# A gated cross-attention and mixture-of-experts kernel: a shorter scale chain, nine early tiles, another prologue and another order in the last batch

## The chip, the cores and the metric

The kernel runs on one core of a Trainium2 chip. A core has a matrix engine (TensorE, PE in the rows; PEld is its weight load), a vector engine (VectorE, DVE), a scalar engine (ScalarE, ACT), GpSimd (POOL), and a queue engine that issues DMAs (SyncE, SP). Each works through its own list of instructions in order; they wait for each other by semaphores. The metric is the device time of one launch in microseconds (us), the median over runs.

## The reference

```python
# x: 8 x 512 x 256, ctx: 8 x 512 x 192, all float32
x = x + tanh(g_xattn) * attention(layernorm(x), ctx)       # 4 heads of 64
x = x + tanh(g_ffn)   * moe(layernorm(x))                  # 8 experts, the best 2 by router
# layernorm: (x - mean) / sqrt(var + 1e-5); the moe applies its own with 1e-6 on top
# attention: q = x Wq, k = ctx Wk, v = ctx Wv, softmax(q k / 8) v, then Wo, + bo
# moe: logits = ln(x) Wr; gates = softmax over the two best;
#      sum over those two experts e of gate_e * (gelu(ln(x) W1_e + b1_e) W2_e + b2_e)
```

## The kernel before

Every product that needs float32 accuracy is made of three float16 products (high x high, high x low, low x high): a high part is cast by ScalarE, the low part is the float32 value less the high part, made by VectorE or GpSimd. All products go through one helper, `products` (L1051).

**Attention.** A batch of 512 tokens has 16 units (4 token tiles x 4 heads). In unit u of a batch TensorE turns the probabilities of unit u (`turn`, four 128x128 transposes, L1134), makes the scores of unit u+2 (`scores`, two 128x512 products, L1051), and multiplies the turned probabilities of unit u-1 with the values (`weigh`, twelve products of 65 columns; eight with float32 probabilities in the last batch). VectorE takes the row maximum of the scores of unit u+2 (L1647) and the low part of the turned probabilities (L1512); ScalarE makes the exponentials of unit u+1 (L904) and the high part (L922). Four units make a token tile, which VectorE divides by its sums (`normalise`, L1655 and L1657); o_norm says in which units tiles 0 to 2 are done, tile 3 is done in unit 0 of the next batch.

**Side steps.** Beside this, batch b carries steps of other batches, each at the unit that `UNIT_OF` gives it: turning and projecting the attention output of batch b-1 (oT0, oT1, out0, out1), its second normalisation and router (zT0, zT1, logits, prefix), and the turned input and k, q, v of batch b+1 (xT0 to v1). `ROUTE` spreads the router's 12 short steps over VectorE's units; steps 0 to 4 find the best expert, 5 to 10 the second, 11 makes `hot16`, which TensorE's `prefix` step counts with small products; VectorE's `places` then makes the row numbers (five short instructions, the last a cast to slot_i, L1438). GpSimd sends the rows to a table in HBM with indirect DMAs (`scatter`, L728) only after that cast.

**GpSimd's list** in a batch: low part of the next context (L685), add of the bias to the residual (`residual`, L690), scaling of two pieces of W1 (L717, 2.8 us each), low parts of xT (L736), the scale of the second normalisation (`scale_of_z`, L699 to L708: seven linked instructions on 4 numbers a partition), low parts of W1 (L712), low parts of zT, the scale of the first normalisation of batch b+2, and the scatter. ScalarE applies the z scale in units 7 and 8 (`normalise_z`, L867), and zT0 stands after unit 9.

**Weights of the second layer (W2)** come in 16 pieces, each cast by ScalarE (`w2_high`, L897) and then reduced to its low part by VectorE (`w2_low`, L1547). Pieces 0 and 1 are done in batch 0 (`FIRST_W2`), the others in the last batch (batch 7, "eighth") by the tables `LAST_W2_HIGH` and `LAST_W2_LOW`. The last batch carries only side steps of batch 6.

**Prologue.** SyncE loads, VectorE makes the low parts of the projections (`split_projection`, L1362 and L1364), the statistics of batches 0 and 1 (`x_stats`, L1335 and L1340), TensorE makes k, xT, q and v of batch 0, and SyncE copies k (8 DMAs) and then q (4 DMAs) into the head layout (`place`, L557, arena<-arena). 110 dummy products (L1155) fill the time before the first real one.

**Expert stage.** 36 tiles of 256 rows: 7 early ones (`EARLY_TILES`), whose rows are all there before the last two batches are routed, 18 late, 7 mixed, 4 pairs of halves. In each round TensorE makes the hidden layer of tile j+1, turns the rows of tile j+2 (`rows_turn`, L1178) and makes the output of tile j. In early tiles ScalarE casts the hidden layer's high part (`SCALAR_HIGH`), in others VectorE does. VectorE computes the tables of tiles between rounds: `plan_mixed` (with its `plan`) before round 4, `plan_halves` before 5, `plan_late` before 6; SyncE waits for the third table value, for 8 pad writes and for all rows before it loads tile EARLY_TILES.

## Time and profile before

| | us |
|---|---|
| median of 3 runs | 765.27 |
| the three runs | 764.75, 765.27, 769.51 |
| the profiled execution | 769.73 |
| its span (first to last instruction) | 768.0 |
| TensorE busy in it | 711.1 (93%) |
| VectorE busy | 595.5 (78%) |
| ScalarE busy | 448.3 (58%) |
| GpSimd busy | 369.6 (48%) |
| prologue | 0 to 28 |
| batches 0 to 6 | 28 to 301 |
| batch 7 | 301 to 351 |
| expert stage, and what follows TensorE's last product | 351 to 759, 759 to 768 |

A timeline row reads: start, duration (us), engine, line, operation, output and input tiles, count, and in brackets how long that engine sat idle just before and what ended it. Rows of equal instructions are merged, so a merged duration holds small gaps. The profiled execution is 4.5 us above the median, and one of the three timed runs is as high.

### The profile page before, as it was taken

To read this page: it belongs to the slowest core of one execution; us is meant where nothing else is said; L and a number is where in the kernel's file an instruction comes from. 1 tells how busy PE (TensorE), PEld (TensorE's weight loads), DVE (VectorE), ACT (ScalarE), POOL (GpSimd) and SP (SyncE) were. 2 spreads that over 40 slices of the span, in tenths; PEclk is the share of its full clock that TensorE was granted. 3 is DMA by queue.
4 is the path that set the end of the run, shared out by engine and by line. 5 is a ranking of instruction groups with operands and counts; after the bars stand their busy time and mean duration, and the time that the engine had idled before them with its cause. 6 is when DMAs were issued, how large, how long until landed. Compare 5 with 4: busy or idle time off the path is not lost.

```text
span 768.0 us, 22695 instructions
## 1 busy us (share of the span) xinstructions
PE 711.1 (93%) x7218; PEld 597.3 (78%) x7219; DVE 595.5 (78%) x1431; ACT 448.3 (58%) x905; POOL 369.6 (48%) x337
## 2 busy tenths in 40 slices
PE   8798989898989897888999899998999999999995
PEld 6566776767676766787888788998998899989984
DVE  6787999889898988877578877767777677777763
ACT  3687889888888886777665343344433333333321
POOL 3586547878888887434336332231330433223323
PEclk9898999999999999988999999999999999999998
DMA  8653444645454545564336422454227423222313
GB/s 230 199 144 98 111 132 123 176 124 174 122 176 114 157 106 184 187 194 162 81 54 183 73 51 48 97 140 125 44 50 254 69 42 55 45 52 41 55 16 40
DMA packets 68720, 86.92 MB, mean 113 GB/s; under 512 B 7200, under 2 KB 61728, under 8 KB 68448
## 3 DMA queue, kind: packets, MB, share of 16 engines
q1 hardware_dynamic: 55120, 67.63, 30.4%
...
## 4 chain that ended last, share of the span: by engine, by line
PE 52%; POOL 16%; DVE 10%; issue 9%; ACT 8%; DMA 2%; DVEq 1%; ACTq 0%; POOLq 0%; SPq 0%
PE psum L1051 47%; POOL expert_rows L728 4%; POOL stage L717 3%; PE psum L1134 2%; ACT arena L904 2%; PE psum L1178 1%; POOL arena L685 1%; DVE arena L1547 1%; PE psum L1074 1%; POOL arena L736 1%; ACT arena L922 1%; DVE late L1701 1%; DMA out<-v_y,y_idx 1%; DVE v_z L1672 1%; DVE neg_max L1647 1%
## 5 line engine op out<-in xcount | busy, mean ns | idle before, releaser
L980 ACT ACTIVATE late<-psum,b_s 128x256 f32<-128x256 f32 (+1 forms) x320 | 124.9, 450 | 139.3 <-PE psum L1051 139.2
L1051 PE MATMUL psum<-arena,late 128*128 x1728 | 194.6, 273 | 1.0 <-DVE late L1701 0.6
L1051 PE MATMUL psum<-v_z,w_hi 128*128 128x256 f16 (+1 forms) x1248 | 186.9, 262 | 4.2 <-DVE v_z L1681 3.9
L1051 PEld LDWEIGHTS psum<-arena,late 128*128 128x128 f16 x1728 | 168.7, 98 | 21.2 <-issue 1.8
L1051 PE MATMUL psum<-v_z,w_lo 128*128 128x256 f16 x496 | 135.5, 273 | 0.0
L1051 PEld LDWEIGHTS psum<-v_z,w_hi 128*128 x1248 | 116.6, 98 | 17.4 <-issue 6.0
L798 POOL DMA_INDIRECT acc_rows<-v_y,y_idx x36 | 58.0, 1611 | 132.9 <-DVE v_y L1727 108.7
L798 POOL DMA_INDIRECT out<-v_y,y_idx x34 | 54.1, 1591 | 125.6 <-DVE v_y L1727 85.2
L1701 DVE TENSOR_TENSOR late<-late 128x512 f16<-128x512 f32 x144 | 98.5, 692 | 6.2 <-ACT late L993 2.1
L904 ACT ACTIVATE arena<-psum,neg_max 128x512 f32<-128x512 f32 x128 | 88.2, 690 | 11.8 <-DVE neg_max L1647 11.8
L1647 DVE TENSOR_REDUCE neg_max<-psum 128x1 f32<-128x512 f32 x128 | 87.1, 681 | 10.1 <-PE psum L1051 9.0
L1134 PE MATMUL psum<-ident,arena 128*128 128x128 f32 x512 | 83.2, 286 | 12.1 <-ACT arena L904 10.6
L1512 DVE TENSOR_TENSOR arena<-psum,arena 128x512 f16<-128x512 f32 x112 | 76.6, 684 | 16.0 <-ACT arena L922 15.5
L922 ACT ACTIVATE arena<-psum 128x512 f16<-128x512 f32 (+1 forms) x128 | 77.1, 602 | 7.6 <-PE psum L1134 7.4
L1051 PE MATMUL psum<-arena 128*128 128x512 f16 x256 | 78.9, 392 | 0.2 <-DMA arena<-arena 0.2
L908 ACT ACTIVATE v_z<-v_z 128x512 f16<-128x512 f32 x35 | 22.0, 630 | 91.0 <-DVE v_z L1672 91.0
L1699 DVE CAST late<-late 128x512 f16<-128x512 f32 x116 | 49.7, 428 | 28.7 <-ACT late L980 24.4
L1134 PEld LDWEIGHTS psum<-ident,arena 128*128 128x128 f32 x512 | 57.3, 145 | 17.5 <-ACT arena L904 12.5
L1051 PEld LDWEIGHTS psum<-v_z,w_lo 128*128 x496 | 48.7, 98 | 5.8
L1672 DVE TENSOR_SCALAR v_z<-psum,els_s,elb_s 128x256 f32<-128x256 f32 (+1 forms) x80 | 37.3, 513 | 16.9 <-issue 15.3
L1051 PEld LDWEIGHTS psum<-v_y,arena 128*128 128x128 f16 (+1 forms) x704 | 42.6, 120 | 9.4 <-issue 2.2
L717 POOL TENSOR_SCALAR stage<-stage 128x1024 f32<-128x1024 f32 x16 | 44.2, 2775 | 3.7 <-DMA stage<-in_w1T 3.0
...
## 6 DMA issues: line engine op xcount, KB each, us to landing
...
```

The costliest lines, as they stand in the source:

```text
L717: pool.tensor_scalar(stage[s][:, :], stage[s][:, :], W_SCALE, None, ALU.mult).then_inc(stage_scaled, 1)
L798: pool.indirect_dma_start(to, bass.IndirectOffsetOnAxis(ap=y_idx[par][:, s:s + 1], axis=0), y_out[par][:, s, :], None, compute_op=ALU.add) ...
L904: act.activation(prob[t], bank_s[t], ACT.Exp, bias=neg_max[:, t:t + 1]).then_inc(exp_done, 1)
L922: act.activation(pT[t] if final else pT_hi[t], bank_t[t], ACT.Copy).then_inc(pT_hi_done, 1)
L980: last = act.activation(hid[:, m, cols], bank_h[m][:, cols], ACT.Gelu, bias=b1_s[:, bass.ds(e * HC + 2 * m + i, 1)], scale=1.0 / W_SCALE)
L1051: last = pe.matmul(dst, a, b_, start=start and i == 0, stop=stop and i == len(pairs) - 1)
L1134: last = pe.transpose(bank_t[t][:, k * P:(k + 1) * P], prob[t][:, k * P:(k + 1) * P], ident[:, :])
L1512: v.tensor_tensor(pT_lo[t], bank_t[t], pT_hi[t], ALU.subtract).then_inc(pT_lo_done, 1)
L1647: v.tensor_reduce(neg_max[:, t:t + 1], bank_s[t], AX.X, ALU.max, negate=True).then_inc(max_done, 1)
L1672: last = v.tensor_scalar(z_aff[:, c, s * wide:(s + 1) * wide], bank[:, c * TILE + s * wide:c * TILE + (s + 1) * wide], els_s[:, col], elb_ ...
L1699: v.tensor_copy(h_hi[h][:, cols], hid[:, m, :]).then_inc(h_hi_done, 1)
L1701: v.tensor_tensor(h_lo[h][:, cols], hid[:, m, :], h_hi[h][:, cols], ALU.subtract).then_inc(h_lo_done, 1)
```

## The change

It consists of these edits.

- `scale_of_z`: 1/sqrt(var+1e-5) followed by 1/sqrt of the scaled variance plus 1e-6 becomes one power of an affine expression of var: two linked instructions where seven were. It also stands before the low parts of xT in GpSimd's list.
- `ROUTE`: steps 6 to 11 move into unit 13 (steps 4 to 7 before the low part, 8 to 11 after it); the prefix moves from unit 15 to 14, ScalarE's `gap` from 15 to 14, and the third normalisation from unit 14 to 13.
- Eighth batch: pieces 8, 9, 10 of W2 are cast in units 9, 10, 11 (were 11, 12, 13) and reduced in 10, 11, 12 (were 12, 13, 14); 11 is reduced in unit 14; piece 13's low part moves behind the fourth normalisation. Batch 0: pieces 0 and 1 in units 7 and 9 (were 13 and 14), the casts of W1 one unit later.
- Prologue: 24 dummy products after xT1 and 40 after v1; x_stats of batch 1 behind q1's low part; the split of Wo behind the first two row maxima; q is copied in two token ranges (the first 128 tokens first), and the first four units wait only for that range; GpSimd's residual of batch 0 behind the low part of the context.
- Nine early tiles instead of seven (16 late ones instead of 18, 25 full tiles as before). `plan` and its waits leave `plan_mixed` and `plan_halves`, so that five pieces of planning stand between rounds 3 to 8 instead of three between rounds 3 to 6.

```diff
-        "prefix": 15}
+        "prefix": 14}
-    AT = {..., "gap": 15, "o_norm": (5, 9, 14), "w1_first": (4, 5, 10, 11)}
+    AT = {..., "gap": 14, "o_norm": (5, 9, 13), "w1_first": (5, 6, 11, 12)}
-    LAST_W2_HIGH = {..., 11: (8,), 12: (9,), 13: (10,), 14: (11, 12)}
-    LAST_W2_LOW = {..., 12: (8,), 13: (9,), 14: (10, 11)}
-    FIRST_W2 = {13: 0, 14: 1}
+    LAST_W2_HIGH = {..., 9: (8,), 10: (9,), 11: (10,), 14: (11, 12)}
+    LAST_W2_LOW = {..., 10: (8,), 11: (9,), 12: (10,), 14: (11,)}
+    FIRST_W2 = {7: 0, 9: 1}
-    ROUTE = {(12, 3): (0, 1, 2, 3), (13, 0): (4, 5), (13, 1): (6, 7), (14, 0): (8, 9), (14, 1): (10, 11)}
+    ROUTE = {(12, 3): (0, 1, 2, 3), (13, 0): (4, 5, 6, 7), (13, 1): (8, 9, 10, 11)}
...
-            place(FIRST, "q", 0)
+            place_first_q()
...
-                link(z_step, c + 1, pool.tensor_scalar(rs[:, 2, :], var, LN_EPS, None, ALU.add))
-                link(z_step, c + 2, pool.tensor_tensor(rs[:, 3, :], rs[:, 2, :], half[:, :], ALU.pow))
...
-                link(z_step, c + 7, pool.tensor_tensor(rs[:, 7, :], rs[:, 3, :], rs[:, 6, :], ALU.mult))
+                link(z_step, c + 1, pool.tensor_scalar(rs[:, 2, :], var, 1.0 + LN2_EPS, LN_EPS * LN2_EPS, ALU.mult, ALU.add))
+                link(z_step, c + 2, pool.tensor_tensor(rs[:, 7, :], rs[:, 2, :], half[:, :], ALU.pow))
...
-            pool.wait_ge(gates_done, 1)
-            residual(0)
...
+                    if b == 0:
+                        pool.wait_ge(gates_done, 1)
+                        residual(0)
...
+                if step.name == "xT1":
+                    fill(FILL_X)
+            fill(FILL_Q)
...
+            w2_low(PROBS - 1)
             rows_scale(1, 1, expert_of(1))
```

VectorE's list at the end of an ordinary batch, unit 14 and the start of unit 15 (neg_max is the row maximum, hot is hot16, p_inv and late the normalisation), in the kernel before:

```order
L1647 TENSOR_REDUCE neg_max<-psum 128x1
L1395 TENSOR_TENSOR tmp<-tmp,code 128x32
L1399 TENSOR_REDUCE top<-tmp 128x4
L1512 TENSOR_TENSOR arena<-psum,arena 128x512
L1401 TENSOR_TENSOR hots<-code,top 128x32
L1422 TENSOR_TENSOR hot<-hots 128x32
L1423 TENSOR_TENSOR top<-top 128x4
L1655 RECIPROCAL p_inv<-psum 128x4
L1657 TENSOR_TENSOR late<-psum,p_inv 128x256
L1647 TENSOR_REDUCE neg_max<-psum 128x1
L1512 TENSOR_TENSOR arena<-psum,arena 128x512
```

Routing steps 8 to 11 and the normalisation lie around the low part of unit 14. After the change, from the low part of unit 13 to that of unit 14 (v_z is the low part of v1):

```order
L1531 TENSOR_TENSOR arena<-psum,arena 128x512
L1414 TENSOR_TENSOR tmp<-tmp,code 128x32
L1418 TENSOR_REDUCE top<-tmp 128x4
L1420 TENSOR_TENSOR hots<-code,top 128x32
L1441 TENSOR_TENSOR hot<-hots 128x32
L1442 TENSOR_TENSOR top<-top 128x4
L1669 RECIPROCAL p_inv<-psum 128x4
L1671 TENSOR_TENSOR late<-psum,p_inv 128x256
L1482 SCALAR_TENSOR_TENSOR v_z<-psum,v_z 128x8x64
L1661 TENSOR_REDUCE neg_max<-psum 128x1
L1531 TENSOR_TENSOR arena<-psum,arena 128x512
```

The second half of the routing and the normalisation now stand ahead of v1's low part and of the row maximum of unit 14 (the row before the last).

VectorE's list in batch 0 around units 7 to 9 after the change (L1565 is w2_low, L1354 the statistics, L1484 the low part of q0 or q1):

```order
L1661 TENSOR_REDUCE neg_max<-psum 128x1
L1531 TENSOR_TENSOR arena<-psum,arena 128x512
L1565 SCALAR_TENSOR_TENSOR arena<-late,arena 128x1024
L1354 BN_STATS stats<-arena 128x6
L1484 SCALAR_TENSOR_TENSOR arena<-psum,arena 128x512
L1661 TENSOR_REDUCE neg_max<-psum 128x1
L1531 TENSOR_TENSOR arena<-psum,arena 128x512
```

The third row was not there before; it now stands ahead of q0's low part and of the row maximum that unit 8 takes.

GpSimd's list at the start of batch 2 after the change (L695 is the context's low part, L700 the residual, L722 and L717 the W1 pieces, L709 to L712 the z scale, L741 the low parts of xT):

```order
L695 TENSOR_TENSOR arena<-arena 96x1024
L700 TENSOR_TENSOR late<-late,tanh_bo 128x1024
L722 TENSOR_SCALAR stage<-stage 128x1024 x2
L709 TENSOR_TENSOR rs<-mv,minus 128x4
L710 TENSOR_SCALAR rs<-mv 128x4
L711 TENSOR_TENSOR rs<-rs,half 128x4
L712 TENSOR_TENSOR rs<-rs 128x4
L741 TENSOR_TENSOR arena<-rows_r,arena 128x512 x2
L717 TENSOR_TENSOR w_lo<-stage,w_hi 128x1024 x2
```

The z scale has four rows where it had nine, and stands ahead of the xT rows instead of behind them. In batch 0 the row L700 stands in the same way behind L695; before, the residual stood in front of it.

## Rows read from the trace of the kernel before

**Rows 1.** Stages; columns: stretch, then busy us of PE, PEld, DVE, ACT, POOL, clock, DMA.
```profile
70.00:75.00 5.00, 5.00 (x49) 4.46 (x48) 3.82 (x6) 3.09 (x6) 4.92 (x3) 0.67 0.00 0
184.00:223.00 39.00, 36.01 (x424) 27.18 (x425) 34.51 (x87) 33.86 (x64) 31.74 (x32) 1.00 0.52 147
301.00:351.00 50.00, 38.74 (x300) 34.87 (x301) 41.82 (x94) 34.35 (x57) 20.35 (x22) 0.85 0.56 176
351.00:759.00 408.00, 400.60 (x3858) 359.83 (x3856) 298.68 (x728) 168.16 (x397) 131.80 (x94) 1.00 0.37 80
```
**Rows 2.** Prologue, timeline: q products, q1's low part, Wo's split, first scores, first exponential.
```profile
15.12 4.44 PE L1051 MATMUL psum<-arena,wqo 128*128 128x512 f16 x12 [1.88 <-DVE arena L1472]
20.22 0.69 DVE L1465 SCALAR_TENSOR_TENSOR arena<-psum,arena 128x512 f16<-128x512 f32 x1 [1.13 <-ACT arena L856]
25.02 2.45 POOL L690 TENSOR_TENSOR late<-late,tanh_bo 128x1024 f32<-128x1024 f32 x1 [4.46 <-DVE tanh_bo L1490]
25.31 2.71 DVE L1364 SCALAR_TENSOR_TENSOR wqo<-stage,wqo 128x512 f16<-128x512 f32 x1
25.40 1.81 PE L1051 MATMUL psum<-arena 128*128 128x512 f16 x4 [0.24 <-DMA arena<-arena]
28.73 1.28 ACT L904 ACTIVATE arena<-psum,neg_max 128x512 f32<-128x512 f32 x2 [3.97 <-DVE neg_max L1647]
```
**Rows 3.** Batch 0, chain of waits in order of time (start, us, what).
```profile
32.30 2.13 POOL arena L685
52.29 2.78 POOL stage L717
```
**Rows 4.** Batch 0, timeline: GpSimd's W1 low parts; waits at the batch's end.
```profile
42.27 4.20 POOL L712 TENSOR_TENSOR w_lo<-stage,w_hi 128x1024 f16<-128x1024 f32 x2
60.20 1.04 ACT L897 ACTIVATE arena<-late 128x1024 f16<-128x1024 f32 x1
61.27 1.23 DVE L1547 SCALAR_TENSOR_TENSOR arena<-late,arena 128x1024 f16<-128x1024 f32 x1 [2.08 <-ACT arena L897]
61.87 0.66 PE L1134 MATMUL psum<-ident,arena 128*128 128x128 f32 x4 [1.07 <-ACT arena L904]
67.23 0.84 PE L1051 MATMUL psum<-v_z,arena 128*128 128x65 f16 x12 [1.29 <-DVE arena L1512]
```
**Rows 5.** An ordinary batch, timeline: TensorE's prefix and oT0; q0, xT lows, z scale's end.
```profile
220.26 0.17 PE L1051 MATMUL psum<-hot,before 128*128 128x8 f16 x1 [0.77 <-DVE hot L1422]
224.72 0.63 PE L1074 MATMUL psum<-ident,late 128*128 128x128 f32 x4 [0.88 <-DVE late L1657]
235.16 2.26 POOL L736 TENSOR_TENSOR arena<-rows_r,arena 128x512 f16<-128x512 f32 x2
239.23 1.46 PE L1051 MATMUL psum<-arena,wqo 128*128 128x512 f16 x6
242.29 1.09 ACT L867 ACTIVATE rows_b<-late,rs 128x256 f32<-128x256 f32 x2 [0.88 <-POOL rs L707]
```
**Rows 6.** Batch 7, timeline: its start, the z scale, its end.
```profile
299.98 2.63 DVE L1438 CAST slot_i<-slot_f 128x8 int32<-128x8 f32 x1
300.22 2.35 POOL L690 TENSOR_TENSOR late<-late,tanh_bo 128x1024 f32<-128x1024 f32 x1
303.90 0.63 PE L1074 MATMUL psum<-ident,late 128*128 128x128 f32 x4 [3.13 <-DVE late L1657]
319.43 0.34 POOL L702 TENSOR_TENSOR rs<-rs 128x4 f32<-128x4 f32 x1 [0.18 <-POOL rs L701]
323.64 1.09 ACT L867 ACTIVATE rows_b<-late,rs 128x256 f32<-128x256 f32 x2 [2.02 <-POOL rs L707]
325.36 0.66 PE L1134 MATMUL psum<-ident,arena 128*128 128x128 f32 x4 [2.35 <-ACT arena L904]
349.82 1.94 PE L1074 MATMUL psum<-ident,late 128*128 128x128 f32 x8 [3.13 <-DVE late L1657]
```
**Rows 7.** Expert stage, timeline: TensorE turns the rows of tile 7.
```profile
425.38 0.63 PE L1178 MATMUL psum<-ident,rows_r 128*128 128x128 f32 x4 [2.16 <-issue]
```

77 lines of the change are left out of this document (46 added, 31 removed).

## The prediction, made before the changed kernel was run

> **What bounds the kernel now.** I read the stages first, then TensorE's waits in each, then the queue that ends each wait. From 351 to 759 TensorE is busy for 400.6 of 408.0 us [rows 1]: the expert stage is bound by its products, and nothing but its few waits can be won there. An ordinary batch takes 39.0 us with TensorE busy for 36.0 of it; the other 3 us are short waits, on VectorE or on ScalarE behind it. Batch 7 is another matter: 50.0 us with TensorE busy for 38.7, at a mean granted clock of 0.85 [rows 1]. The clock has two levels, 1.2 and 2.4 GHz, so a mean of 0.85 is 0.15 x 2 x 50 = 15 us at the lower. The stretch 70 to 75 shows the same after batch 0 (0.67). The places that matter are therefore the prologue, the two ends of batch 0, both ends and the middle of batch 7, and one wait among the expert tiles.
>
> **Prologue.** The q products wait 1.88 us for their input and then run at the lower level: 12 of 512 columns in 4.44 us [rows 2]. The full level is what the unhurried stages show, 6 such products in 1.46 us or less [rows 5], so 12 take about 2.8. With 24 dummy products in the gap I expect the full level: q1's low part, done at 20.91, comes 1.8 us earlier. The q copies can then be issued at about 19.2, right behind those of k, and the first scores, which waited for them until 25.40, need only half of the issues. Four short router steps and the statistics still stand ahead of them on VectorE; I take the scores at 24.1, that is -1.3. The larger part lies behind: VectorE's split of Wo took 2.71 us, because GpSimd's residual (2.45 us, from 25.02) ran beside it, and only then came the row maxima; the exponential waited until 28.73 [rows 2]. With the split behind the two maxima and the residual moved, the exponential can start when ScalarE has normalised batch 1's input, near 25.3: -3.4. The first units at full clock give about 0.5 more. Term: -3.9; bounds 0 (something else holds ScalarE) and -4.5.
>
> **Batch 0.** The chain of waits runs through GpSimd from 32.30, the context's low part, to the last scaling of W1, which ends at 55.07 [rows 3]. The residual (2.45 us) now lies in it. With a start 4 us earlier the chain still ends 1.5 us earlier, so TensorE loses at most the rest there, and the W1 cast has moved one unit back as well; I count it at nothing and keep +1.5 for the range. At the end of the batch three waits of TensorE, the first 1.07 and the last 1.29 us, come from W2 pieces 0 and 1 standing among ScalarE's and VectorE's work (VectorE sat 2.08 us idle for the cast and then took 1.23) [rows 4]; about 3.7 us go, and with them the lower clock behind 67.23, which the stretch 70 to 75 shows: some 5.5 us at half speed, 2.5 given back. The same pieces now fall in units 7 and 9. There ScalarE casts piece 0 only after q0's high part, so VectorE stops for it ahead of the row maximum that unit 8 takes: 1.04 for the cast, 1.23 for the low part, about one more for what is late behind them, less a slack of half a unit. I price unit 7 at +2.4 and unit 9, where no side step precedes, at +1.6. GpSimd makes W1's low parts (4.20 us from 42.27) in those very units [rows 4], and a VectorE instruction with two SBUF inputs beside GpSimd's residual took 2.71 us where q1's low part, as many columns from PSUM, took 0.69 [rows 2]; that is in the 2.4 in part only. Term: -3.7 - 2.5 + 4.0 = -2.2; bounds +2 and -6.
>
> The Trainium skill, "GPSIMD Engine Reference", section 1, Specifications, gives GpSimd's SBUF interfaces as shared with VectorE, with contention for VectorE instructions that have two SBUF inputs; w2_low is one. By that rule alone both low parts wait for whole GpSimd instructions and the term would be about +1; it is the third case below.
>
> **Ordinary batches (1 to 6).** TensorE waits 0.77 us for hot16 and 0.88 us for normalisation 3 [rows 5]. VectorE has no gap between unit 13 and that normalisation, and the change only permutes its list: the same instructions stand ahead of normalisation 3, so oT0 starts at the same time, give or take the 0.2 us that the now unbroken chain of short steps costs. The prefix wait does not go: hot16 is ready 1.3 us earlier, but it is asked for one unit (1.6 us) earlier. The low parts of xT move behind the z scale: they ended at 237.42 and q0 wanted them at 239.23 [rows 5]; now they wait for the statistics and two links and end near 239.9, a wait of 0.7. Against it the z scale is there 4.6 us earlier and ScalarE's 0.88 us wait is gone. Term: 6 x (+0.2) = +1; bounds -3 and +4.
>
> **Batch 7.** At its start the cast to slot_i, 0.17 us elsewhere, took 2.63 because GpSimd's residual ran (300.22, 2.35 us), and oT0 waited 3.13 us [rows 6]. The prefix one unit earlier puts this cast ahead of the residual; an ordinary 0.7 to 0.9 of wait stays: -2.4. In the middle the z scale had reached its fourth instruction at 319.43 and was used at 323.64; the new chain ends where the fourth stood, 3.9 us earlier. ScalarE waited 2.02 and TensorE 2.35 us for it [rows 6]: -2.0, as ScalarE's other work is then next. At the end the routing is finished before W2's pieces, and normalisation 3 no longer stands behind piece 13's low part (1.23) and the places: of 3.13 us [rows 6] I leave 1.8, and the waits for rows and hot16 ahead of it shrink too: -3.0 together. Eight transposes took 1.94 us there, where four take 0.63 in an ordinary batch [rows 5, 6]; over the batch's 15 us at the lower level, of which the waits fill more than half, I take -5.0. Against this ScalarE gets three casts (1.04 each by batch 0's [rows 4]) into units 9 to 11, beside zT0 and zT1: +2.5. Term: -2.4 - 2.0 - 3.0 - 5.0 + 2.5 = -9.9; bounds -5 and -12.
>
> **Expert stage.** TensorE waited 2.16 us to turn tile 7 [rows 7], because its rows are loaded only after the third table, the pad writes and all scatters. That point is now tile 9, two rounds of 10.8 us later, so it goes, with about 0.5 of waits for tables in the rounds around it; the hidden layers of tiles 7 and 8 move from VectorE (78% busy) to ScalarE, which is busy for 168 of 408 us [rows 1]. The loops do two tiles less by register, which no row prices. Term: -2.4; bounds 0 and -3.5.
>
> **Sum.** -3.9 - 2.2 + 1.0 - 9.9 - 2.4 = -17.4, from 769.73: 752.3. The median of before is 765.27, 4.5 lower. One stall that this change removes is a coincidence of two engines (2.4 us, with some 1.6 of lower clock behind it): if runs near 765 lack it, they gain that much less, and end at the same 752; if they have it, at 748. I forecast **752.0 us**.
>
> **Rivals.**
> 1. Forecast, 747 to 757: chance 0.55.
> 2. The gain in batch 7 is half of what I think, since ScalarE with the three casts becomes what ends each wait. For it: zT0's and zT1's four casts stand in the same two units. Against: ScalarE is busy for only 34.4 of 50 us. 765.3 - 17.4 + 4 + 5 = about 757 to 758: 0.16.
> 3. W2's low parts in units 7 and 9 wait for GpSimd's W1 instructions and the lower clock follows there: +3 for the waits, +2.5 for the clock, 757.5; with rival 2's loss up to 762. For it: the 2.71 us row. Against: part of the prologue's lead covers it. 0.14.
> 4. The change does not do what it says for the clock: the dummy products leave q at the lower level and the waits of batch 7 only move. Then -3 (exponential), -4, -2.4 and the rest as priced: 762 to 766. 0.10.
> 5. Slower: the reordered list at units 13 to 15 lets TensorE idle twice within a unit in every ordinary batch (for hot16 and then for unit 14's low part), and it falls to the lower level, as it did behind batch 0's waits of 1.07 and 1.29. A stretch like that costs 2.8 us and the waits about 1.5: six times 4.3 = 26, so 778. It decides from 2.2 us per batch on. Against: waits of 0.77 and 0.88 left the clock at 1.00 [rows 1, 5]. 0.05.
>
> **How the numbers follow.** Range 745 to 761: it holds the forecast, rival 2, most of rival 3 and the lower bounds of the terms. About what a measurement of this kernel can tell from no change is 1%, 7.7 us. Faster by over 1% (below 757.6): case 1, half of cases 2 and 3: 0.74. Within 1%: the other halves and case 4: 0.21. Slower: 0.05.
>
> **What would show each step.** First exponential near 25.3 and q products at 0.22 us each; no wait above 0.5 us in units 13 to 15 of batch 0, but one of about 1 to 2.5 before unit 10's transposes; ordinary batches still 39.0 +- 0.4 long with a prefix wait near 0.9; slot_i's cast at 0.17 throughout; no wait of ScalarE on the z scale; batch 7 at about 40 us with a clock above 0.95; no wait of 2 us at tile 9. Wrong would be: an ordinary batch that differs by over 1 us either way, or a batch 7 above 45 us.

## The result, and the profile after

| | before | after |
|---|---|---|
| median of the runs | 770.43 us (8 runs, 764.75 to 776.99) | 760.42 us (8 runs, 760.06 to 764.26) |
| profiled execution | 769.73 us, span 768.0 | 760.34 us, span 758.6 |
| mean granted clock | 0.974 | 0.992 |

The ratio is 0.988, with a 95% interval of 0.986 to 0.990: the change makes the kernel faster by 1.2%. Forecast were 752.0 us and 17.4 us less than the profiled execution of before; measured are 9.4 less. Three runs had given 765.27 for the kernel before; the eight, which include these three, give 770.43, so its own level moves by more than half of what is in question. 760.42 lies near the upper end of the range of 745 to 761, but the gain is little more than half of the one forecast. From here on lengths are therefore taken between fixed marks inside each profiled execution: the first exponential, then TensorE's transposes of oT0 that begin the late part of each batch, and TensorE's end. A batch's stretch runs from its predecessor's oT0 to its own.

| from, to (us) | before | after | difference | forecast |
|---|---|---|---|---|
| start, first exponential | 28.73 | 27.27 | -1.46 | -3.4 |
| to batch 0's oT0 | 40.90 | 41.69 | +0.79 | -2.2 - 0.5 |
| batches 1 to 5 | 193.85 | 195.23 | +1.4 | +1.0 |
| batch 6 (with the head of batch 7) | 40.42 | 37.83 | -2.6 | -2.4 + 0.2 |
| batch 7 | 45.92 | 40.30 | -5.6 | -7.5 |
| expert stage, to TensorE's end | 409.27 | 407.01 | -2.3 | -2.4 |
| behind it | 8.9 | 9.3 | +0.4 | 0 |

(The prediction's -3.9 for the prologue is split here: -3.4 to the first exponential, -0.5 for the first units of batch 0. oT0 of a batch is turned in the next one, so the collision at the head of batch 7 is in the row of batch 6.) What is missing is the prologue and batch 0: -6.1 forecast, -0.7 measured, 5.4 of the 8 us. Another 1.9 are missing in batch 7.

The stages after, in the columns of [rows 1]:

```profile
70.00:75.00 5.00, 5.00 (x61) 4.43 (x60) 4.27 (x8) 4.29 (x9) 4.92 (x3) 1.00 0.02 5
184.00:223.00 39.00, 35.46 (x422) 26.64 (x422) 34.70 (x86) 33.59 (x64) 29.76 (x26) 1.00 0.52 147
300.00:342.00 42.00, 36.47 (x313) 32.27 (x312) 38.60 (x92) 35.70 (x59) 22.10 (x19) 0.95 0.68 211
342.00:750.00 408.00, 401.22 (x3862) 360.58 (x3862) 298.02 (x725) 172.77 (x406) 131.18 (x89) 1.00 0.39 81
```

Behind batch 0 the clock is at its upper level, where it was 0.67, and in batch 7 it is 0.95 for 0.85. In these stretches the clock does what the change was to do for it, and still batch 0 is no shorter. The prologue after, timeline, against [rows 2]:

```profile
16.41 2.75 PE L1059 MATMUL psum<-arena,wqo 128*128 128x512 f16 x12 [0.66 <-DVE arena L1491]
19.83 0.69 DVE L1484 SCALAR_TENSOR_TENSOR arena<-psum,arena 128x512 f16<-128x512 f32 x1 [0.60 <-ACT arena L862]
20.62 5.47 SPq L567 DMA_DIRECT2D arena<-arena  x8
25.92 1.02 PE L1059 MATMUL psum<-arena 128*128 128x512 f16 x4 [0.76 <-DMA arena<-arena]
27.27 1.28 ACT L910 ACTIVATE arena<-psum,neg_max 128x512 f32<-128x512 f32 x2 [0.61 <-DVE neg_max L1661]
28.20 0.69 DVE L1383 SCALAR_TENSOR_TENSOR wqo<-stage,wqo 128x512 f16<-128x512 f32 x1
```

The q products run at 0.23 us each (4.44 us before, 2.75 now), Wo's split takes 0.69 for 2.71, and the exponential follows the first scores by 1.35 us for 3.33. Yet the scores start at 25.92, 0.5 later than before: they wait for the copy of q, whose first issue is at 20.62. Batch 0 after:

```profile
31.14 2.13 POOL L695 TENSOR_TENSOR arena<-arena 96x1024 f16<-96x1024 f32 x1 [6.58 <-ACT arena L838]
33.23 2.37 POOL L700 TENSOR_TENSOR late<-late,tanh_bo 128x1024 f32<-128x1024 f32 x1
43.43 4.22 POOL L717 TENSOR_TENSOR w_lo<-stage,w_hi 128x1024 f16<-128x1024 f32 x2
45.59 1.05 ACT L903 ACTIVATE arena<-late 128x1024 f16<-128x1024 f32 x1
46.67 2.05 DVE L1565 SCALAR_TENSOR_TENSOR arena<-late,arena 128x1024 f16<-128x1024 f32 x1 [1.35 <-ACT arena L903]
49.58 0.67 DVE L1661 TENSOR_REDUCE neg_max<-psum 128x1 f32<-128x512 f32 x1
50.99 0.52 PE L1059 MATMUL psum<-v_z,arena 128*128 128x65 f16 x12 [2.11 <-DVE arena L1531]
```

GpSimd's residual (33.23) stands in the chain behind the context's low part. In unit 7 VectorE sits idle 1.35 us for ScalarE's cast of the W2 piece, then needs 2.05 us for the low part, since GpSimd's W1 low parts run beside it until 47.65; TensorE loses 2.11. A wait of 0.61 follows while VectorE still works off that delay, and one of 0.97 behind the second piece; the run with the pieces moved back (w2_back) has none of the three.

An ordinary batch, batch 7 and the wait before its prefix, against [rows 5, 6]:

```profile
199.09 2.27 POOL L741 TENSOR_TENSOR arena<-rows_r,arena 128x512 f16<-128x512 f32 x2
201.51 1.46 PE L1059 MATMUL psum<-arena,wqo 128*128 128x512 f16 x6 [0.75 <-POOL arena L741]
218.78 0.17 PE L1059 MATMUL psum<-hot,before 128*128 128x8 f16 x1 [0.80 <-DVE hot L1441]
299.23 0.28 DVE L1457 CAST slot_i<-slot_f 128x8 int32<-128x8 f32 x1
302.02 0.63 PE L1082 MATMUL psum<-ident,late 128*128 128x128 f32 x4
335.41 0.17 PE L1059 MATMUL psum<-hot,before 128*128 128x8 f16 x1 [2.53 <-DVE hot L1441]
```

The collision is gone (0.28 for 2.63, and no wait for 3.13 before oT0). New are a wait of 0.75 before q0 in each ordinary batch, and one of 2.53 before batch 7's prefix, which had 0.91. At tile 9 nothing waits, so [rows 7] has no counterpart.

### The profile page after: what moved, and what is told of

Read it like the earlier page. It is cut to its first block, busy times and chain, and to the rows that moved or that the text cites. A ratio compares the mean times of both kernels' runs of the same rounds, so it can differ in the third digit from the quotient of the medians.

```text
span 758.6 us, 22693 instructions
## 1 busy us (share of the span) xinstructions
PE 705.3 (93%) x7282; PEld 593.1 (78%) x7283; DVE 590.3 (78%) x1423; ACT 451.9 (60%) x913; POOL 359.1 (47%) x297
## 4 chain that ended last, share of the span: by engine, by line
PE 51%; DVE 16%; ACT 9%; issue 9%; POOL 7%; DMA 5%; DVEq 1%; SPq 0%; ACTq 0%; POOLq 0%
PE psum L1059 46%; DVE neg_max L1661 3%; DVE arena L1531 2%; POOL arena L741 2%; ACT arena L910 2%; DMA rows_r<-expert_rows 2%; ACT arena L928 2%; PE psum L1082 2%; PE psum L1195 1%; PE psum L1145 1%; POOL expert_rows L733 1%; DMA acc_rows<-v_y,y_idx 1%; DVE arena L1565 1%; DMA out<-v_y,y_idx 1%; DVEq L387 1%
## 5 line engine op out<-in xcount | busy, mean ns | idle before, releaser
L804 POOL DMA_INDIRECT acc_rows<-v_y,y_idx x40 | 65.1, 1627 | 148.1 <-DVE v_y L1742 124.1
L804 POOL DMA_INDIRECT out<-v_y,y_idx x30 | 47.5, 1585 | 111.4 <-DVE v_y L1742 67.3
L1145 PE MATMUL psum<-ident,arena 128*128 128x128 f32 x512 | 80.7, 280 | 6.3 <-ACT arena L910 6.1
L1059 PE MATMUL psum<-arena 128*128 128x512 f16 x256 | 76.0, 379 | 0.8 <-DMA arena<-arena 0.8
L1714 DVE CAST late<-late 128x512 f16<-128x512 f32 x108 | 46.4, 430 | 24.6 <-ACT late L986 20.3
L1145 PEld LDWEIGHTS psum<-ident,arena 128*128 128x128 f32 x512 | 55.2, 141 | 9.8 <-ACT arena L910 6.9
L1059 PEld LDWEIGHTS psum<-v_y,arena 128*128 128x128 f16 (+1 forms) x704 | 40.8, 118 | 12.7 <-DVE arena L1531 6.6
L722 POOL TENSOR_SCALAR stage<-stage 128x1024 f32<-128x1024 f32 x16 | 44.7, 2802 | 4.2 <-DMA stage<-in_w1T 3.6
```

The costliest lines, as they stand in the source:

```text
L722: pool.tensor_scalar(stage[s][:, :], stage[s][:, :], W_SCALE, None, ALU.mult).then_inc(stage_scaled, 1)
L804: pool.indirect_dma_start(to, bass.IndirectOffsetOnAxis(ap=y_idx[par][:, s:s + 1], axis=0), y_out[par][:, s, :], None, compute_op=ALU.add) ...
L1059: last = pe.matmul(dst, a, b_, start=start and i == 0, stop=stop and i == len(pairs) - 1)
L1145: last = pe.transpose(bank_t[t][:, k * P:(k + 1) * P], prob[t][:, k * P:(k + 1) * P], ident[:, :])
L1714: v.tensor_copy(h_hi[h][:, cols], hid[:, m, :]).then_inc(h_hi_done, 1)
```

## The experiments

Seventeen kernels ran, each beside the kernel before. Labels that begin with `b_` are the kernel before with one or two parts of the change; the others are the changed kernel with parts undone or, in best_c, moved further. "To exponential" is counted from TensorE's transposes of the input (12.20 before, 13.33 after), as these come between 12.07 and 14.15 in different executions with nothing to show for it in the code.

| run | ratio to before, 95% | to exponential | batch 0 | batch 2 | batch 6 | batch 7 | experts |
|---|---|---|---|---|---|---|---|
| before | 1 | 16.53 | 40.90 | 37.84 | 40.42 | 45.92 | 409.3 |
| after | 0.988 (0.986, 0.990) | 13.94 | 41.69 | 39.05 | 37.83 | 40.30 | 407.0 |
| w2_back | 0.991 (0.988, 0.994) | 13.75 | 43.75 | 39.05 | 37.83 | 41.56 | 407.2 |
| res_front | 0.985 (0.980, 0.989) | 13.74 | 40.79 | 39.06 | 37.84 | 41.55 | 407.0 |
| w2_res | 0.986 (0.982, 0.990) | 13.48 | 40.14 | 39.05 | 37.83 | 40.31 | 405.9 |
| one_copy | 0.988 (0.983, 0.992) | 14.52 | 41.39 | 39.07 | 37.84 | 40.41 | 406.1 |
| no_fill | 0.985 (0.981, 0.989) | 13.28 | 41.65 | 39.06 | 37.85 | 40.31 | 405.9 |
| z_behind | 0.980 (0.978, 0.981) | 13.61 | 42.46 | 38.16 | 36.93 | 40.30 | 406.9 |
| res_z | 0.981 (0.978, 0.983) | 13.45 | 40.68 | 38.16 | 36.93 | 41.53 | 406.7 |
| best_a | 0.978 (0.975, 0.980) | 13.69 | 40.39 | 38.14 | 36.92 | 41.53 | 407.6 |
| best_c | 0.982 (0.978, 0.985) | 13.56 | 40.43 | 38.16 | 36.93 | 40.29 | 407.2 |
| best_d | 0.981 (0.978, 0.985) | 14.73 | 40.84 | 38.14 | 36.93 | 40.36 | 405.6 |
| b_pro | 0.997 (0.995, 0.999) | 13.43 | 43.20 | 37.85 | 40.45 | 47.25 | 410.0 |
| b_pro2 | 0.997 (0.994, 0.999) | 13.59 | 41.15 | 37.84 | 40.41 | 44.29 | 409.6 |
| b_res | 1.003 (1.000, 1.006) | 13.80 | 42.21 | 37.87 | 40.45 | 47.12 | 409.6 |
| b_route | 0.994 (0.991, 0.997) | 16.53 | 40.34 | 38.30 | 37.54 | 43.93 | 412.1 |
| b_last | 0.991 (0.988, 0.994) | 14.84 | 43.37 | 38.30 | 37.55 | 43.72 | 413.1 |
| b_tiles | 0.997 (0.995, 0.999) | 16.71 | 41.20 | 37.84 | 40.41 | 44.30 | 406.8 |
| b_z | 0.992 (0.989, 0.995) | 16.72 | 40.69 | 37.76 | 39.42 | 42.16 | 413.5 |

How far a column may be trusted can be read from kernels whose code is the same there. Batches 2 and 6 repeat to 0.05 us from kernel to kernel of one kind. Batch 0 moves by 1.1 (41.39 to 42.46 in after, one_copy, no_fill and z_behind, where only the prologue or a later batch differs), batch 7 by 1.3 in the changed kernels and 3 in the old ones (44.29 to 47.25), each with the clock, and the expert stage by 2 to 4.

### The early W2 pieces and the residual

```diff
-        FIRST_W2 = {7: 0, 9: 1}
+        FIRST_W2 = {13: 0, 14: 1}
```


> The changed kernel with the two early W2 pieces of the first batch back in units 13 and 14 (everything else as changed). Theory (the pieces in units 7 and 9 are what eats the lead that the prologue gives): the tenth exponential of the batch, which starts at 50.28 in the changed kernel behind the wait [2.03 <-DVE neg_max], starts 2 to 3 us earlier, at 47.5 to 48.3, and the weighing wait of 2.11 on VectorE's low piece is gone; at the batch's end waits of about 1.1 to 2 us each come back on TensorE, so that the turn of oT0, 68.96 now, lands between 68 and 69.5 and the whole is 759.5 to 761. Rival A (the pieces buy nothing at the end, they only cost): no waits come back, oT0 at 66 to 67, the whole 757.5 to 758.5. Rival B (something else than the pieces delays units 7 to 10): the tenth exponential stays at 50, oT0 later than 70, the whole 761.5 to 763.

w2_back: the wait of 2.11 is gone and the exponential that started at 50.28 starts at 48.17, as the theory said; but the end then costs more than the theory had (oT0 at 70.11, not 68 to 69.5), and the median is 763.05:

```profile
45.37 2.43 SPq L527 DMA_DIRECT2D stage<-in_w1T  x2
47.91 8.59 SPq L556 DMA_DIRECT2D arena<-arena  x12
60.78 0.59 PE L1059 MATMUL psum<-arena 128*128 128x512 f16 x2 [2.04 <-DMA arena<-arena]
65.39 0.54 PE L1059 MATMUL psum<-v_z,arena 128*128 128x65 f16 x12 [2.75 <-DVE arena L1531]
```

The new wait of 2.04 is on the copy of batch 1's k and q. In SyncE's queue these copies stand behind the reload of W1's stage, which waits for GpSimd's low part of W1. With the pieces at the end GpSimd's chain so holds TensorE through SyncE's queue. The changed kernel itself has no wait for these copies. Part of the 2.1 us that batch 0 gets longer is clock: 0.65 between 25 and 35 and 0.86 between 60 and 70 here, 1.00 in the changed kernel.

```diff
+            pool.wait_ge(gates_done, 1)
+            residual(0)
             def batch(b, par):
...
-                    if b == 0:
-                        pool.wait_ge(gates_done, 1)
-                        residual(0)
```


> The changed kernel with GpSimd's residual of batch 0 back in front of the batch loop, so ahead of the low half of the next context. Theory (the residual in the chain costs GpSimd 1.2 us ahead of W1's scaling, the low halves of xT and the low half of W1): the W1 scaling starts at 34.5 instead of 35.69, the low half of xT ends at 42.3 instead of 43.47, TensorE's wait of 0.39 before q0 goes, the low half of W1 ends at 46.5 instead of 47.65 so that VectorE's first W2 low piece takes 1.2 to 1.4 instead of 2.05; oT0 at 67.5 to 68.3 instead of 68.96 and the whole 759.3 to 760. Rival (the batch is set by other waits, or the residual in front now collides with VectorE's split of Wo and delays the second row maximum): the turn of oT0 stays within 0.3 of 68.96, the whole 760.1 to 760.8.

res_front: batch 0 is 0.9 shorter (40.79; oT0 at 67.52) and the median 759.55: the theory's numbers, with an interval that overlaps that of the changed kernel. 0.9 is less than the 1.1 by which this stretch moves; what shows the effect is the rows. W1's low parts now end at 45.68, before VectorE's W2 piece starts, which takes 1.23 for 2.05, and the wait of 2.11 is 1.28:

```profile
43.55 2.13 POOL L717 TENSOR_TENSOR w_lo<-stage,w_hi 128x1024 f16<-128x1024 f32 x1 [0.39 <-ACT w_hi L943]
46.06 1.23 DVE L1564 SCALAR_TENSOR_TENSOR arena<-late,arena 128x1024 f16<-128x1024 f32 x1 [0.80 <-ACT arena L902]
49.55 0.52 PE L1058 MATMUL psum<-v_z,arena 128*128 128x65 f16 x12 [1.28 <-DVE arena L1530]
```

The changed kernel's wait of 0.39 before q0, for the low part of xT, is gone too. Of the changed kernels, the six with the residual in front take 40.14 to 40.84 for batch 0, the five with it in the chain 41.39 to 43.75.

> Both of the two edits: the W2 pieces back in units 13 and 14 and the residual of batch 0 in front. Theory (each costs what its own run says and they do not overlap, as the pieces' price is the queue of VectorE and the residual's that of GpSimd): the sum of the two gains over the changed kernel within 0.5 us, 758.5 to 760.5. Rival (the residual's price is only paid through the pieces, by the shared time of VectorE's subtraction and GpSimd's): equal to the run with the pieces back alone within 0.3 us.

w2_res: batch 0 in 40.14, oT0 at 66.53, 758.70. SyncE's queue in this run, and TensorE's longest wait at the batch's end:

```profile
42.72 2.85 SPq L527 DMA_DIRECT2D stage<-in_w1T  x2
45.67 8.87 SPq L556 DMA_DIRECT2D arena<-arena  x12
61.90 0.84 PE L1058 MATMUL psum<-v_z,arena 128*128 128x65 f16 x12 [1.39 <-DVE arena L1530]
```

Reload and copies are 2.2 to 2.7 us earlier than with the pieces alone moved back, and the wait for them is gone. So the two prices do not add: moving the pieces back costs 2.1 us with the residual in the chain, and with it in front gives 0.65 (0.3 in the later pair res_z and best_a), which is within the 1.1 that batch 0 moves by. Once GpSimd is on time the place of the pieces hardly matters.

```diff
+                    if b == 0:
+                        pool.wait_ge(gates_done, 1)
+                        residual(0)
```


> The kernel before with GpSimd's residual of batch 0 (one instruction of 2.4 us) inside the batch loop behind the context's low half, nothing else. Theory (this position is one of the two things that took the prologue's lead back: GpSimd stands idle where the residual was, and everything behind the context's low half comes 1.2 to 2.4 us later: W1's scaling, xT's low half, W1's low half, SyncE's reload of W1 and behind it in its queue the copies of q and k for batch 1): TensorE waits before q0, 2 to 2.5 us longer, and batch 0 is 1 to 2.5 us longer (turn of oT0 at 70.6 to 72.1 for 69.63); the whole 1 to 2.5 us above before. Rival (GpSimd has slack there): the turn of oT0 within 0.4 of 69.63.

b_res: in the kernel before, batch 0 gets longer by 1.3 (42.21), and the median is 0.3% higher. The wait that grows is not the one before q0, as the theory had it, but one at 56.07 (1.97, before 1.05), where the exponential stands behind ScalarE's cast of a W1 piece and this cast waits 1.12 for GpSimd's scaling. The turn of oT0 came at 68.49 and not at 70.6 or later, because the start was earlier: with the residual away Wo's split took 0.69, without being put behind the row maxima.

### The prologue

> The kernel before with the new prologue alone (the two fills, the copy of the first q in two ranges, Wo's split behind the two row maxima, the statistics of the second batch behind q1, the late wait for Wo). GpSimd's residual stays in front and the early W2 pieces stay in units 13 and 14. Theory (the prologue is worth what it was forecast to be once nothing in batch 0 takes it back): first exponential at 26.3 to 27.3, the turn of oT0 at 66.5 to 67.5 where the kernel before has 69.63, from there as before; the whole 2 to 3 us below the kernel before's runs beside it. Rival (the lead is lost in batch 0 whatever stands there, as batch 0 is bound by GpSimd's chain from the context's low half on, which starts at the same time): the turn of oT0 at 69 to 70, the whole within 1 us of before.

b_pro has the edits of the prologue without the residual's move and the W2 pieces'. From the transposes to the first exponential it takes 13.43 for 16.53, but batch 0 takes 43.20, oT0 is turned at 69.22, as the rival said, and only 0.3% is left. ScalarE's W1 pieces stand in units 10 and 11 there, before GpSimd has scaled them:

```profile
50.82 2.77 POOL L728 TENSOR_SCALAR stage<-stage 128x1024 f32<-128x1024 f32 x1 [1.96 <-DMA stage<-in_w1T]
53.63 1.06 ACT L949 ACTIVATE w_hi<-stage 128x1024 f16<-128x1024 f32 x1 [1.12 <-POOL stage L728]
55.31 0.66 PE L1148 MATMUL psum<-ident,arena 128*128 128x128 f32 x4 [1.98 <-ACT arena L915]
```

```diff
-    AT = {..., "w1_first": (4, 5, 10, 11)}
+    AT = {..., "w1_first": (5, 6, 11, 12)}
```


> The run of the prologue alone once more, with ScalarE's W1 pieces of the first batch in units 5, 6, 11 and 12 in place of 4, 5, 10 and 11. Theory (with the earlier start ScalarE stands at W1's third and fourth piece before GpSimd has scaled it, and holds the exponential behind it): TensorE's wait of 1.98 on ScalarE in unit 10, at 55.31, falls under 1, and the stretch from the first exponential to the turn of oT0, 43.20 with the old units, falls to 40.1 to 41.3; the whole 2 to 3.5 us below the runs of before. Rival (the lower clock of that run between 50 and 70 was the cost): the stretch stays at 42.5 or more unless the clock is at the upper level there.

b_pro2: the wait falls to 0.74 and batch 0 to 41.15: the theory, at the edge of its numbers. oT0 is at 67.74 where before has 69.63, but the median gains no more than 0.3% (767.31).

```diff
-            place_first_q()
+            place(FIRST, "q", 0)
...
-                        pe.wait_ge(q_first_placed, Q_DMAS)
```


> The changed kernel with the copy of the first q in one range of tokens, four issues, instead of two ranges, eight issues. Theory (the four issues behind the first range hold SyncE back and the split moves no arrival forward): the first scores start at 25.2 to 25.9 (25.92 now), the context's load is issued at 23.7 instead of 26.22 and W1's at 26.5 instead of 28.93, ScalarE's wait of 0.64 on the context is gone, oT0 0.5 to 1.5 us earlier than 68.96, the whole 759 to 760. Rival (the smaller first range does land earlier): first scores at 26.5 to 27, the context's load earlier too, the whole 760.3 to 761.

```profile
25.95 1.83 PE L1059 MATMUL psum<-arena 128*128 128x512 f16 x4 [0.94 <-DMA arena<-arena]
```

one_copy: 12.79 us from the transposes to these scores, where the three other kernels of the same series and the changed kernel have 12.13 to 12.59. So four copies of 128 KB each land 0.2 to 0.7 us behind four of 32 KB each: the split is worth that little, the queue time it costs in SyncE as little, and the whole is equal (760.13). Neither theory gets its full number. The Trainium skill, "DMA: Bandwidth & Descriptors", section "Anatomy of one DMA — SWDGE (gpsimd) path", puts the fixed cost of a transfer that GpSimd issues at about 2.0 us, most of it the receipt of the write and not its bytes. These copies are issued by SyncE, and the trace has a like number for them: 2.1 us in the median from issue to landing for the eight smaller copies of the changed kernel (1.9 to 3.2), and 2.4 for those of 128 KB.

```diff
-        WARMING, FILL_X, FILL_Q = 110, 24, 40
+        WARMING, FILL_X, FILL_Q = 110, 0, 0
```


> The changed kernel without the two fills of TensorE in the prologue. Theory (the fills keep the clock at its upper level and cost no wait of their own): q's products run at the lower clock (1.4 us longer for 12 products), the copy of q lands about 1 us later and the first exponential starts at 27.8 to 28.5; the units behind it run at the lower clock to about 34 and batch 0's turn of oT0 lands at 70 to 71 (68.96 in the changed kernel), the whole 761.5 to 762.5. Rival (the clock of the prologue costs nothing as the copy's landing and ScalarE's and VectorE's work set the pace): first exponential within 0.5 of 27.3, the whole 760 to 761.

```profile
15.53 2.75 PE L1059 MATMUL psum<-arena,wqo 128*128 128x512 f16 x12 [1.82 <-DVE arena L1491]
24.16 1.87 PE L1059 MATMUL psum<-arena 128*128 128x512 f16 x4
```

no_fill: the theory falls here. With no fill and the same idle time ahead of them (1.82), q's products ran at the upper level all the same, and the whole is no slower (759.04).

> The fastest so far (residual in front, early W2 pieces in 13 and 14, z scale behind xT's low halves) without the two fills. Theory (the fills only raise the chance that q's products run at the upper clock and put the 40 products of 2.4 us in TensorE's queue where it waits anyhow; they are worth at most 1 us): from the first transposes of x to the first exponential 13.2 to 14.0 us, with the fills 13.7; the whole 754 to 756. Rival (they are worth their clock): the q products at the lower clock, 1.4 to 1.8 us more to the first exponential, the units behind it at the lower clock too, the whole 756.5 to 758.

best_d is the same edit on another base: here q's products were at the lower level (14.73 to the exponential), as the rival said, and the whole is 755.7 for 754.8, as the theory said. Over all profiles without fills, the time from the x transposes to the first v product was 5.45 to 5.5 us in three and 7.0 to 7.4 in five; with fills it was 5.5 to 5.7 in all eleven. The fills do what they are for, but what they avoid is a loss of 1.6 us in some executions.

### The z scale

```diff
-                if b > 0:
-                    scale_of_z(b - 1)
                 for step in steps_of(b):
                     if step.kind == "xT":
                         turned_low(step)
+                if b > 0:
+                    scale_of_z(b - 1)
```


> The changed kernel with GpSimd's short z scale back behind the two low halves of xT (it stays short). Theory (what is left of the z scale's move in the ordinary batches is the wait of 0.75 before the first q product on xT's low half, paid in each of six batches against a wait of ScalarE on the z scale that the short chain has removed anyhow): the wait before q0 falls to 0.1 or less, the stretch of batch 2, 39.05 in the changed kernel and 37.84 before, falls to about 38 and that of the others by 0.2 to 0.8; the whole 756 to 759. Rival A (each ordinary batch is set by a ring of other waits, prefix and weighing, which give back what this one frees): every stretch stays within 0.1 of 39.04 and the whole within 0.7 of the changed kernel. Rival B (the z scale becomes late for ScalarE's normalisation of z): a new wait of 0.4 or more on ScalarE's z normalisation, stretches of 39.3 to 39.6, the whole 762 to 764.

z_behind, the largest effect found: 755.82 us, 4.6 us below the changed kernel, and a ratio of 0.980, whose interval (0.978 to 0.981) lies clear of the changed kernel's (0.986 to 0.990). Every batch from 1 to 6 is 0.9 shorter (38.13 to 38.20, and 36.93), a little more than the theory had. GpSimd and TensorE at the place where the changed kernel waits 0.75:

```profile
194.87 2.27 POOL L741 TENSOR_TENSOR arena<-rows_r,arena 128x512 f16<-128x512 f32 x2
197.10 0.19 POOL L709 TENSOR_TENSOR rs<-mv,minus 128x4 f32<-128x4 f32 x1
199.11 4.22 POOL L717 TENSOR_TENSOR w_lo<-stage,w_hi 128x1024 f16<-128x1024 f32 x2
199.16 1.46 PE L1059 MATMUL psum<-arena,wqo 128*128 128x512 f16 x6
```

And in the changed kernel, where GpSimd first idles for z's statistics and then makes the scale while the low parts stand behind:

```profile
197.08 0.20 POOL L709 TENSOR_TENSOR rs<-mv,minus 128x4 f32<-128x4 f32 x1 [0.72 <-DVE mv L1371]
197.72 1.04 POOL L711 TENSOR_TENSOR rs<-rs,half 128x4 f32<-128x4 f32 x1 [0.18 <-POOL rs L710]
```

```diff
-                link(z_step, c + 1, pool.tensor_scalar(rs[:, 2, :], var, LN_EPS, None, ALU.add))
...
+                link(z_step, c + 1, pool.tensor_scalar(rs[:, 2, :], var, 1.0 + LN2_EPS, LN_EPS * LN2_EPS, ALU.mult, ALU.add))
+                link(z_step, c + 2, pool.tensor_tensor(rs[:, 7, :], rs[:, 2, :], half[:, :], ALU.pow))
```


> The kernel before with the short z scale in its old place, behind xT's low halves, nothing else. Theory (the chain's length costs each ordinary batch 0.7 us, and the eighth the wait of 2.35 on ScalarE with the exponential behind z's normalisation): the stretches of batches 3 to 5 fall from 38.8 to 39.0 to 38.1 to 38.3, the stretch of batch 7 from 45.92 to 42.5 to 44; the whole 4 to 7 us below the runs of before. Rival (in the kernel before the ordinary batches are set by the routing's place in units 13 and 14, so the short chain frees nothing): the stretches stay at 38.8 or over, only batch 7 moves, the whole within 2.5 us of before.

b_z, the short chain alone, in its old place: batches 3, 4 and 5 take 37.89, 37.77 and 38.07 (39.01, 38.78 and 38.76 before), batch 7 takes 42.16, and the ratio is 0.992: the theory, with stretches a little below its numbers. Batch 2 takes 37.76 for 37.84: there the long chain had cost nothing. The gain in batches 1 to 7 is 9.0 us by the stretches (1.3 of it is lower clock in batch 1 of before); 4.2 of it are not in the time, as the expert stage of this profile has a late row load and lower clock behind it (0.67 between 590 and 595):

```profile
588.56 0.66 PE L1173 MATMUL psum<-ident,rows_r 128*128 128x128 f32 x4 [2.29 <-DMA rows_r<-expert_rows]
```

### Batch 7 and the expert stage

```diff
-        ..., "prefix": 15}
+        ..., "prefix": 14}
...
-        ..., "gap": 15, ..., "o_norm": (5, 9, 14), ...
+        ..., "gap": 14, ..., "o_norm": (5, 9, 13), ...
...
-        ROUTE = {(12, 3): (0, 1, 2, 3), (13, 0): (4, 5), (13, 1): (6, 7), (14, 0): (8, 9), (14, 1): (10, 11)}
+        ROUTE = {(12, 3): (0, 1, 2, 3), (13, 0): (4, 5, 6, 7), (13, 1): (8, 9, 10, 11)}
```


> The kernel before with only the routing's second half in units 12 and 13, the prefix in 14 and the third normalisation and the gap one unit earlier. Theory (the collision of VectorE's slot cast with GpSimd's residual at the head of each batch is what the routing's move removes, for 2.6 us once, in the eighth batch's head where the residual falls beside the cast): the stretch from batch 6's to batch 7's turn of oT0 falls from 40.42 to 37.8 to 38.0, and batch 7's own stretch, 45.92, by 0 to 2 us; the whole 2.5 to 5 us below the runs of before. Rival (the W2 order made that room, as VectorE's and ScalarE's W2 pieces stand in the same units): the stretch stays at 40 or over and the whole is within 1 us of before or above it, as the prefix now waits for the routing in unit 14.

b_route: the theory, with batch 6's stretch a little below its numbers (37.54 for 37.8 to 38.0), batch 7's 43.93, ratio 0.994. The routing alone removes the collision, and batches 3 to 5 stay (38.99, 38.79, 38.77), while batch 2 gets 0.46 longer (38.30). The wait before batch 7's prefix is already 2.73 here.

> The kernel before with the routing, the prefix, the third normalisation and the gap moved as in the run of these alone, and the eighth batch's order of W2 pieces as changed (the last low piece behind the batch too); the z scale stays long, seven tiles, old prologue. Theory (the order of the W2 pieces removes the waits at the batch's end and with them part of the lower clock, and the z scale gives nothing in this batch): the stretch of batch 7, 45.92 before and 43.93 with the routing alone, falls to 40.3 to 41.6 as in the changed kernel; the whole 6 to 9 us below the runs of before. Rival (the z scale was worth the 2.0 us that the forecast gives it): batch 7 at 42.3 to 43.5, with a wait of ScalarE on the z scale or of TensorE behind zT0, the whole 4 to 6 us below.

b_last: the order of the W2 pieces on top of that brings 0.2 us (43.72, just above the rival's 43.5), and the rival was right. By the rows it is an exchange: the last wait, 2.13 before the turn of oT0 in b_route, is gone, and waits of 0.55 and 1.05 on ScalarE are new. What is left in batch 7 is the z scale's wait:

```profile
320.87 0.66 PE L1134 MATMUL psum<-ident,arena 128*128 128x128 f32 x4 [2.35 <-ACT arena L904]
336.48 0.17 PE L1051 MATMUL psum<-hot,before 128*128 128x8 f16 x1 [2.79 <-DVE hot L1422]
```

> The kernel before with nine early tiles in place of seven and the planning of the slots spread over the tiles 4 to 7, nothing else. Theory (the wait of 2.16 before tile 7 goes and the clock holds): the expert stage from the eighth batch's turn of oT0 to TensorE's end falls from 409.27 to 406.5 to 407.3, batches as before, the whole 2 to 3 us below the runs of before. Rival (planning only moves, two more tiles on the early path wait for the tables elsewhere): the stage stays at 408.8 or over, with a new wait of 1.5 or more between tiles 4 and 9.

b_tiles: the expert stage in 406.80, the theory's number. Every run with seven early tiles has a wait at tile 7, of 1.7 (b_route) to 2.8 (b_last), and none with nine has one at tile 9. In b_route and b_last the clock also fell behind it, to 0.66 and 0.71 for 5 us, so nine tiles are worth up to 1.7 us more there than b_tiles alone shows.

### Combinations

> The changed kernel with the residual of batch 0 in front and the z scale behind xT's low halves, the early W2 pieces left in units 7 and 9. Theory (the residual is worth 0.9 us and the z scale's place 4.5 to 5.5, and they add up; the W2 pieces' place is worth 0.65 at most once GpSimd runs earlier): from the first exponential to the turn of oT0 40.8 (41.69 in the changed kernel, 40.4 with the pieces back), ordinary stretches 38.1 to 38.2, the whole 754.3 to 755.8. Rival (the pieces in units 7 and 9 take the residual's gain with them when the batch behind runs faster): 41.7 or more there, the whole 755.8 to 757.

> A try for the fastest: the changed kernel with the residual of batch 0 in front, the early W2 pieces back in units 13 and 14 and the z scale behind xT's low halves. Theory (the gains of the single runs add up): turn of oT0 at 66.5, ordinary stretches as in the run with the z scale behind alone, the whole that run's gain below 758.7, so 755 to 758. Rival: the ordinary stretches do not move, the whole 758 to 759.5.

res_z and best_a both land at 754.8 us; the intervals of their ratios, 0.981 and 0.978, overlap. Against the changed kernel that is 5.6 us less. res_z needs two moves of code, both of them back to where the kernel before had them.

```diff
-    LAST_W2_LOW = {..., 10: (8,), 11: (9,), 12: (10,), 14: (11,)}
+    LAST_W2_LOW = {..., 10: (8,), 11: (9,), 14: (10, 11)}
```


> The fastest so far with the eighth batch's low W2 piece of unit 12 moved into unit 14, behind the routing. Theory (this piece, 2.0 us at 325.88 in the run with the z scale behind, stands in VectorE's queue ahead of the routing's chain that the prefix waits for): TensorE's wait before the prefix falls from 2.4 to 2.5 to under 0.9, the stretch of batch 7 from 40.3 to 41.5 to 38.5 to 40; the whole 753 to 754. Rival (the piece's 1.2 to 2 us come back in unit 14 in front of the last products and of the rows' scaling): the stretch of batch 7 and what follows up to tile 0 unchanged within 0.5, the whole 754.5 to 755.5 or more.

best_c: the wait before the prefix falls to 1.26 (2.3 in best_a, 2.4 to 2.8 in most others), and the prefix stands 1.1 us nearer to the transposes that waited 1.06 before it. So that low piece makes 1.1 us of the wait, and the rest of it has another cause, which no run names. The same time comes back as a wait of 1.73 before the turn of oT0, and the whole is 755.78: the rival.

```profile
326.89 0.17 PE L1058 MATMUL psum<-hot,before 128*128 128x8 f16 x1 [1.26 <-DVE hot L1440]
334.93 1.94 PE L1081 MATMUL psum<-ident,late 128*128 128x128 f32 x8 [1.73 <-DVE late L1670]
```

## Why the prediction was right or wrong, step by step

**Prologue (-3.4; measured -1.5): partly wrong.** The step that failed is that the first scores "need only half of the issues". They do not: before, the copy of q had four issues behind the eight of k, and the first range has four again, about 0.6 us each. The fourth starts at 22.55, and these copies took 1.9 to 3.2 us to land. So the scores came 5.4 us behind q1's low part, where the sum had 5.0 and before had 4.5. The rest held: q products at the upper level (-1.5 to q1's low part for -1.8), and from the scores to the exponential -2.0 for -2.1. The last 1.1 us are a later arrival of the input in this execution, which is in no code. That the q products gained their 1.7 us is in part luck of the comparison: three of the eight kernels without fills have them at the upper level too.

**Batch 0 (-2.2 and -0.5; measured +0.8): wrong, and the largest miss.** TensorE's waits of over 0.25 us in it add up to 8.5 us, where they were 7.4. Three steps failed.

- The residual in the chain of [rows 3] ("I count it at nothing", with 1.5 as its bound). It costs 0.9 (res_front) to 1.8 (res_z against z_behind, of which some is clock), and 1.3 in the kernel before. The chain was read as one that TensorE merely meets at its end. The runs show three places on the way: GpSimd's W1 low parts, which in the changed kernel come late enough to run beside VectorE's W2 piece (0.8 us); ScalarE's cast of W1 (b_res); and SyncE's reload of W1, behind which the next k and q are copied (w2_back).
- The waits at the end. Of the 3.7 us that were to go, 2.7 went; 0.33 and 0.75 are left. The +4.0 in the middle was nearer: 2.11 + 0.61 + 0.97 = 3.7, and 1.28 + 0.61 + 0.97 = 2.9 with the residual in front.
- The clock's -2.5. The clock does fall behind the waits at the end: ten of the thirteen kernels with the pieces in units 13 and 14 show 0.50 to 0.77 in some 5 us between 60 and 75, and none of the six with the pieces in units 7 and 9. But little of it is in this stretch. By themselves the waits would make the stretch 1.0 longer, and it is 0.8 longer, so the clock gave back about 0.2, an estimate from the difference; and w2_res, at 0.83 between 60 and 70, is 0.65 us faster than res_front at 1.00. A part of the lower clock of [rows 1] lies in batch 1, which took 39.46 in that execution and 37.74 to 38.23 in four others with the same code there.

The whole exchange of the end for the middle was credited with 2.2; with the residual out of the way it is 0.3 to 0.65 the other way, no more than this stretch moves by.

VectorE's first W2 low part took 2.05 beside GpSimd's two-input instruction and 1.23 without it; it waits no longer than the GpSimd instruction that runs, here to 47.65, and loses 0.8 us. The second took 1.22, with no such instruction beside it. The Trainium skill's "GPSIMD Engine Reference", section 1, names this contention for VectorE instructions with two SBUF inputs; the first row agrees. Of the "both low parts" that the prediction let wait by it, one did.

**Ordinary batches (+0.2 each; measured +0.03 to +0.29 in batches 3 to 5, +1.4 over batches 1 to 5): right in batches 3 to 5, wrong in 1 and 2.** Batch 2 is 1.21 longer (37.84, then 39.05), over the 1 us that the prediction named as a sign of being wrong. The +1.4 flatters it, as batch 1 of before holds the lower clock just named: the four other kernels with the old code in batches 1 to 5 take 192.3 to 192.7 for them, and the changed kernel 195.2, so the change costs 2.5 to 3.0 there. The term was one number made of two large ones. The wait of 0.7 before q0 was forecast and is 0.75; it costs 0.9 in each of six batches. The short chain gives as much in batches 3 to 6 (37.9 for 38.9 in batches 3 to 5 of b_z) but nothing in batch 2, where the routing's move costs another 0.46 (38.30 in b_route). The prediction named both and let them cancel, without asking whether the first was needed for the second. It was not, and the 5.4 us of six batches were to be had.

**Batch 7 (-9.9 with its head; measured -8.2): near in the waits, wrong in the clock.** The collision: -2.4 forecast, -2.6 measured, and b_route shows it alone (-2.9). Inside the batch the wait of 2.35 on the z scale is gone, for -2.0. At the end 1.46, 0.91 and 3.13 have become 2.53 and 0.32, which is -2.65 for -3.0; but the wait for hot16 before the prefix was to shrink from 0.91 and is 2.53, and this came with the routing (2.73 in b_route). The three casts in units 9 to 11, put at +2.5, show as waits of 0.55 and 1.06 on ScalarE, +1.6. Together that is -3.4 for -2.5. So of the -5.6 about 2.2 are left for the clock, put at -5.0: this is the term that was mis-sized. The last eighth of the stretch still runs at a mean of 0.52 (0.50 before). As batch 7 of the old code moves by 3 us, all these differences hold for one execution of each: the z scale is worth 3.8 by b_z against before (42.16 for 45.92) and 2.1 against b_pro2 and b_tiles (44.3), where the same wait of 2.35 left the clock at 1.00.

**Expert stage (-2.4; measured -2.3): right,** and the run of it alone gives -2.5.

**Of the rivals** none is what happened. The third (W2's low parts beside GpSimd, 757.5 to 762) has the time that was measured, but only a part of its way: one low part of two met GpSimd, for 0.8 us and not 3, and no lower clock followed between 25 and 75. In the chances, case 1 and half of cases 2 and 3 add up to 0.70, not 0.74, and the other halves and case 4 to 0.25, not 0.21.

The ratios of the four single parts, prologue 0.997, routing 0.994, tiles 0.997, short z scale 0.992, multiply to 0.980, good to about 0.005 by their intervals. That is where z_behind and res_z are, and 0.8% below the changed kernel. So what the changed kernel lacks against its parts is mainly the place of the z scale. That is not what it lacks against the forecast: this had +1 for the ordinary batches, and its missing 8 us are in the prologue, batch 0 and batch 7.
